# Expert projections of a routed tower: W1/W3 as stationary 128x128 chunks streamed per tile, instead of held in SBUF as the moving operand

### What does this kernel compute?

```
h   = patch embedding of x                      # 2048 x 128
h   = layernorm(h + attention(h))
tw  = routing weights, 2048 x 16, at most 4 experts of a token not zero
out = 0
for e in range(16):
    a   = silu(xf @ W1[e]) * (xf @ W3[e])       # W1, W3: 128 x 512
    out = out + tw[:, e:e+1] * (a @ W2[e])      # W2: 512 x 128
h   = layernorm(h + out)
```

### What was edited?

W1 and W3 of an expert are no longer held: for each tile, SyncE brings its expert's 128 x 1024 block (512 KB, rows of 4 KB) from DRAM into one of four fixed places, with a load two tiles ahead. The up-projection takes 128x128 chunks of that block as the stationary operand and the turned rows (128 columns) as the moving one, eight chunks a tile, so that the hidden block comes out with the hidden units on the partitions. The turn of the gated block, and ScalarE's copy of it, fall away; silu and product are of the same size. Only W2 (256 KB an expert) is loaded ahead. The results have four places instead of two and two PSUM banks instead of one. The step's order on TensorE is now: up-projection of tile i+1, turn of rows of tile i+2, down-projection of tile i. The convolution's input no longer shares memory with the weights. The seed addition to each sum is made twice.

```
-                    sp.dma_start(wall[:, e * WEXP:(e + 1) * WEXP], wexp[e]).then_inc(w_in, 16)
+                    sp.dma_start(wall[:, e * HC * D:(e + 1) * HC * D], wdown[e]).then_inc(w_in, 16)
...
+            def load_weights(i, w, experts):
+                e = sp.value_load(experts[0:1, bass.ds(i, 1)], min_val=0, max_val=E - 1)
+                sp.dma_start(wcur[w], wup[bass.ds(e * P, P), :]).then_inc(wc_in[w], 16)
...
             load_tile(0, 0, place_early)
             load_tile(1, 1, place_early)
+            load_weights(0, 0, expert_early)
+            load_weights(1, 1, expert_early)
...
                     sp.wait_ge(xt_ps, j * U + (u + 1))
                     load_tile(j * U + (u + 2), u % 2, table)
+                    load_weights(j * U + (u + 2), (u + 2) % U, experts)
...
-                pool.wait_ge(yw_ok, j * U + (u + 2))
-                pool.wait_ge(added[s], j * (8 * U) + (u // 2 * 16 + 16))
+                pool.wait_ge(yw_ok, j * U + (u + 3))
+                pool.wait_ge(added[s], j * (8 * U) + (u // 2 * 16 + 32))
...
-                    in_=yw[:, s, :], in_offset=None, bounds_check=TOKENS + P - 1,
+                    in_=yw[:, u, :], in_offset=None, bounds_check=TOKENS + P - 1,
...
-                nc.vector.tensor_tensor(gu[:, s, :, :].rearrange("p c t -> p (c t)"), act[:, s, :],
+                nc.vector.tensor_tensor(guT[:, s, :, :].rearrange("p c t -> p (c t)"), act[:, s, :],
                                         bank[2 * s + 1][:, :], ALU.mult).then_inc(gu_ok, 1)
...
-            def up(i, s, e):
+            def up(i, s, w, weights):
 
                 pe.wait_ge(xt_ok, i + 1)
-                T.matmul(bank[2 * s][:, :], xT[:, s, :], wall[:, bass.ds(e * WEXP, HID)], start=True, stop=True)
-                T.matmul(bank[2 * s + 1][:, :], xT[:, s, :], wall[:, bass.ds(e * WEXP + HID, HID)],
-                         start=True, stop=True).then_inc(up_ps, 1)
-
-            def hidden_transpose(i, s):
+                pe.wait_ge(wc_in[w], weights)
+                for c8 in range(2 * HC):
+                    last = T.matmul(bank[2 * s + c8 // HC][:, c8 % HC * P:(c8 % HC + 1) * P],
+                                    wcur[w][:, c8 * P:(c8 + 1) * P], xT[:, s, :], start=True, stop=True)
+                last.then_inc(up_ps, 1)
+
+            def down(i, s, e):
                 pe.wait_ge(gu_ok, i + 1)
                 for c4 in range(HC):
-                    last = T.transpose(bank[4 + s][:, c4 * P:(c4 + 1) * P], gu[:, s, c4, :], ident[:, :])
-                last.then_inc(gut_ps, 1)
-
-            def down(i, s, e):
-                pe.wait_ge(gut_ok, i + 1)
-                for c4 in range(HC):
-                    last = T.matmul(bank[6][:, 0:D], guT[:, s, c4, :],
-                                    wall[:, bass.ds(e * WEXP + 2 * HID + c4 * D, D)],
+                    last = T.matmul(bank[5 + s][:, 0:D], guT[:, s, c4, :],
+                                    wall[:, bass.ds(e * HC * D + c4 * D, D)],
                                     start=(c4 == 0), stop=(c4 == HC - 1))
                 last.then_inc(y_ps, 1)
```

More of the change, by code:

```diff
@@ L46 @@
 ROW = D + META
-WEXP = 2 * HID + HC * D
 MAXT = P
@@ L65, in build_program @@
 def build_program(nc, xmain, xrim, taps, wrim, conv_b, gamma, beta, dense_w, dense_b, wqkv_t,
-                  wo_t, wroute, broute, wexp,
+                  wo_t, wroute, broute, wdown, wup,
                   lists, sums_even, sums_odd, out):
@@ L87, in build_program @@
         ident = sb("ident", [P, P])
[L88 to L93, removed]
+        wall = sb("wall", [P, E * HC * D])
+        xcol = sb("xcol", [P, 2, CH, QT])
+        tapsum = sb("tapsum", [P, 5, 6, D])
         wconv = sb("wconv", [P, CH, D])
@@ L189, in build_program @@
         mark = sb("mark", [1, 1])
+        yseed = sb("yseed", [1, 2])
         waited = sb("waited", [1, 2])
@@ L201, in build_program @@
         xT = kblk[:, 1, 0:2 * P].rearrange("p (s d) -> p s d", s=2)
-        yw = kblk[:, 2, 0:2 * D].rearrange("p (s d) -> p s d", s=2)
+        yw = kblk[:, 2, :].rearrange("p (u d) -> p u d", u=U)
         filler = sb("filler", [P, ROW])
@@ L205, in build_program @@
         act = vblkT[:, 0:2, :]
-        gu = vblkT[:, 2:4, :].rearrange("p s (c t) -> p s c t", t=P)
-        guT = vblkT[:, 4:6, :].rearrange("p s (c t) -> p s c t", t=P)
-        ids = sb("ids", [P, 2], I32)
+        guT = vblkT[:, 2:4, :].rearrange("p s (c t) -> p s c t", t=P)
+        ids = sb("ids", [P, U], I32)
+        wcur = [a[:, 4 + 2 * h:6 + 2 * h, :].rearrange("p a t -> p (a t)") for h in range(2) for a in (kblk, vblkT)]
         warm = sb("warm", [P, 1])
@@ L284, in build_program @@
         ctxt_ps = sem("ctxt_ps")
+        wc_in = [sem(f"wc_in{s}") for s in range(U)]
         up_ps = sem("up_ps")
@@ L287, in build_program @@
         gu_ok = sem("gu_ok")
-        gut_ps = sem("gut_ps")
-        gut_ok = sem("gut_ok")
         y_ps = sem("y_ps")
@@ L383, in _, with loads @@
             sp.wait_ge(tail_row_ok, 1)
-            def loads(j, table, tiles=range(2, U + 2), tails_too=False):
+            def loads(j, table, experts, tiles=range(2, U + 2), tails_too=False):
                 for u in (t - 2 for t in tiles):
@@ L393, in _ @@
             with sp.Fori(0, EARLY_STEPS // U) as j:
-                loads(j, place_early, tails_too=True)
+                loads(j, place_early, expert_early, tails_too=True)
             sp.wait_ge(table_ok, 1)
@@ L399, in _ @@
             with sp.Fori(EARLY_STEPS // U, rest) as j:
-                loads(j, place_row)
-            loads(rest, place_row, range(2, U))
+                loads(j, place_row, expert_row)
+            loads(rest, place_row, expert_row, range(2, U))
             for a in range(2):
-                sp.wait_ge(added[a], rest * (8 * U) + (8 * U + 16))
+                sp.wait_ge(added[a], rest * (8 * U) + (8 * U + 32))
                 for h in range(4):
@@ L455, in _ @@
                     pool.wait_ge(zeroed, 48)
-                    for s in range(2):
+                    for n in range(4):
+                        s = n % 2
+                        if n > 1:
+                            pool.wait_ge(added[s], 16)
                         pool.indirect_dma_start(
@@ L477, in add_results @@
                 pool.indirect_dma_start(
-                    out=sums[s], out_offset=bass.IndirectOffsetOnAxis(ap=ids[:, s:s + 1].bitcast(U32), axis=0),
-                    in_=yw[:, s, :], in_offset=None, bounds_check=TOKENS + P - 1,
+                    out=sums[s], out_offset=bass.IndirectOffsetOnAxis(ap=ids[:, u:u + 1].bitcast(U32), axis=0),
+                    in_=yw[:, u, :], in_offset=None, bounds_check=TOKENS + P - 1,
                     compute_op=ALU.add).then_inc(added[s], 16)
@@ L625, in silu_of @@
                 ac.activation(act[:, s, :], bank[2 * s][:, :], ACT.Silu).then_inc(act_ok, 1)
[L627 to L630, removed]
             ac.wait_ge(tail_row_ok, 1)
@@ L636, in _ @@
             silu_of(0, 0)
-            silu_of(1, 1)
-            gut_of(0, 0)
             def hidden(j, last=False):
                 for u in range(U):
-                    if not last or u + 2 < U:
-                        silu_of(j * U + (u + 2), u % 2)
                     if not last or u + 1 < U:
-                        gut_of(j * U + (u + 1), 1 - u % 2)
+                        silu_of(j * U + (u + 1), 1 - u % 2)
             with ac.Fori(0, EARLY_STEPS // U) as j:
@@ L956, in _ @@
             gated(0, 0)
-            dve.wait_ge(up_ps, 1)
-            put_xt(2, 0)
-            gated(1, 1)
             dve.wait_ge(trow_ps, 2)
@@ L969, in _ @@
             nc.vector.tensor_copy(tmp4[:, 2:3], tile_no[:, :]).then_inc(table_ok, 1)
-            nc.vector.memset(tmp4[:, 3:4], 0.0).then_inc(yw_ok, 1)
+            for n in range(2):
+                nc.vector.memset(yseed[:, n:n + 1], 0.0).then_inc(yw_ok, 1)
             def results(j, experts, last=False):
@@ L975, in results @@
                     i = j * U + (u + 1)
-                    if not last or u + 3 < U:
-                        dve.wait_ge(up_ps, i + 1)
-                        put_xt(i + 2, 1 - s)
                     if not last or u + 2 < U:
-                        dve.wait_ge(gut_ps, i)
-                        gated(i + 1, s)
+                        dve.wait_ge(up_ps, i)
+                        put_xt(i + 1, s)
+                    if not last or u + 1 < U:
+                        gated(i, 1 - s)
                     e = dve.value_load(experts[0:1, bass.ds(j * U + u, 1)], min_val=0, max_val=E - 1)
@@ L985, in results @@
                     dve.wait_ge(added[s], j * (8 * U) + (u // 2 * 16 + 16))
-                    nc.vector.tensor_copy(ids[:, s:s + 1], meta[:, bass.ds((j * U + u) * META + E, 1)].bitcast(I32)
+                    nc.vector.tensor_copy(ids[:, u:u + 1], meta[:, bass.ds((j * U + u) * META + E, 1)].bitcast(I32)
                                           ).then_inc(ids_ok, 1)
```

(25 more changed lines are left out.)

### What did one profiled run look like?

One profiled execution on the slowest core, in us unless ns is written; L12 is line 12 of the kernel. 1 busy time (PEld: TensorE's weight loads), 2 busy tenths in 40 slices (PEclk: granted clock), 3 DMA queues, 4 the chain that ended last, 5 costly groups with the idle time before them and its releaser, 6 DMA issues.

```text
span 353.9 us, 6685 instructions
## 1 busy us (share of the span) xinstructions
PE 275.9 (78%) x1774; PEld 183.2 (52%) x1775; DVE 169.8 (48%) x644; ACT 112.6 (32%) x204; POOL 148.6 (42%) x169
## 2 busy tenths in 40 slices
PE   0488979988959986968957999999999999997100
PEld 0233357746737764755522666566666656665000
DVE  1323123386675963796815444344434435443065
ACT  1004326346517535321102323233333323323002
POOL 8100000000067437627777865454554464555320
PEclk9999998999998998999878999999999999999755
DMA  6999555166759322001053343323233232331532
GB/s 199 329 353 336 165 170 214 46 185 178 258 146 396 100 64 79 11 11 43 11 114 94 61 73 48 49 34 47 37 42 47 32 47 39 41 39 18 139 121 119
DMA packets 36742, 40.11 MB, mean 113 GB/s; under 512 B 11156, under 2 KB 30898, under 8 KB 36336
## 3 DMA queue, kind: packets, MB, share of 16 engines
q1 hardware_dynamic: 27040, 34.48, 31.7%
q0 software_dynamic: 8096, 4.97, 10.2%
q10 hardware_dynamic: 1584, 0.39, 0.5%
HBM read 27.99 MB, written 12.27 MB: 114 GB/s over the span
## 4 chain that ended last, share of the span: by engine, by line
PE 48%; SPq 13%; DMA 13%; DVE 8%; issue 7%; ACT 6%; POOL 4%; POOLq 0%; DVEq 0%
PE bank L1263 11%; PE bank L1264 9%; PE bank L1276 9%; SPq L331 6%; DMA wall<-in_xrim 5%; SPq L336 5%; PE bank L1270 5%; PE bank L1125 4%; PE bank L1045 3%; DMA vblkT<-vT 3%; POOL lists L444 3%; DMA sums_odd<-kblk,ids 2%; ACT vblk L568 2%; PE bank L1132 1%; PE bank L1255 1%
## 5 line engine op out<-in xcount | busy, mean ns | idle before, releaser
L444 POOL DMA_INDIRECT lists<-rows,idx x64 | 64.1, 1002 | 123.7 <-DVE idx L858 105.1
L625 ACT ACTIVATE vblkT<-bank 128x512 f32<-128x512 f32 x40 | 23.9, 598 | 106.5 <-PE bank L1264 106.5
L1263 PE MATMUL bank<-wall,kblk 128*128 x80 | 44.2, 635 | 7.7 <-DVE vblkT L932 5.5
L1276 PE MATMUL bank<-wall,vblkT 128*128 x320 | 42.5, 276 | 1.9 <-DVE kblk L989 1.9
L1045 PE MATMUL bank<-wall,wconv 128*128 128x512 f32 (+1 forms) x64 | 31.1, 632 | 15.1 <-DMA wall<-in_xmain 13.6
L1264 PE MATMUL bank<-wall,kblk 128*128 x80 | 41.7, 604 | 0.0
L1276 PEld LDWEIGHTS bank<-wall,vblkT 128*128 128x128 f32 x320 | 38.9, 192 | 2.3 <-issue 2.3
L928 DVE COPY kblk<-bank 128x128 f32<-128x128 f32 x40 | 11.7, 292 | 55.4 <-PE bank L1255 55.4
L477 POOL DMA_INDIRECT sums_even<-kblk,ids x20 | 31.3, 1563 | 10.4 <-DMA sums_odd<-kblk,ids 4.6
L477 POOL DMA_INDIRECT sums_odd<-kblk,ids x20 | 31.2, 1562 | 9.7 <-issue 8.6
L932 DVE TENSOR_TENSOR vblkT<-vblkT,bank 128x512 f32<-128x512 f32 x40 | 27.5, 687 | 11.9 <-ACT vblkT L625 11.9
(11 more groups left out here) (192 smaller groups left out, 361.6 us busy)
## 6 DMA issues: line engine op xcount, KB each, us to landing
wall<-in_wexp SPq DMA_DIRECT2D x16, 768.0 KB
wall<-in_xmain SPq DMA_DIRECT2D x3, 1536.0 KB, 9.8
kblk<-lists SPq DMA_DIRECT2D x40, 64.0 KB
wall<-in_taps SPq DMA_DIRECT2D x2, 960.0 KB, 8.2
wall<-in_xmain SPq DMA_DIRECT2D x2, 768.0 KB, 12.0
wall<-in_xrim SPq DMA_DIRECT2D x4, 384.0 KB, 12.5
sums_odd<-filler SPq DMA_DIRECT2D x1, 1088.0 KB, 5.5
kblk<-kT SPq DMA_DIRECT2D x32, 32.0 KB
```

What stands on the lines that cost most here:

```text
L444: pool.indirect_dma_start(out=lists, out_offset=bass.IndirectOffsetOnAxis(ap=idx[:, q, n:n + 1].bitcast(U32), axis=0), in_=rows[:, q * TPQ ...
L625: ac.activation(act[:, s, :], bank[2 * s][:, :], ACT.Silu).then_inc(act_ok, 1)
L1263: T.matmul(bank[2 * s][:, :], xT[:, s, :], wall[:, bass.ds(e * WEXP, HID)], start=True, stop=True)
L1276: last = T.matmul(bank[6][:, 0:D], guT[:, s, c4, :], wall[:, bass.ds(e * WEXP + 2 * HID + c4 * D, D)], start=(c4 == 0), stop=(c4 == HC - 1))
```

### How long did it take before?

| what | value |
|---|---|
| three timed runs | 359.01, 359.65, 359.77 us; median 359.65 |
| profiled execution | span 353.9 us (first to last instruction; no separate time of that execution is listed) |
| TensorE busy | 275.9 us, 78% of the span |
| GpSimd, VectorE, ScalarE busy | 42%, 48%, 32% |
| granted TensorE clock in the loop over the tiles | 1.00 of full speed |
| DMA moved | 40.11 MB, of which 27.99 MB read from HBM |

### What did the forecast say?

The prediction took TensorE as the loop's bound: about -15 us over 40 tiles, -2 for an earlier start, +1 for later first weights, -2 for less loaded ahead, summing to -18, near 342 us (333 to 353).

### Faster or slower?

Run time went up by 1.1%.

The changed kernel takes 363.06 us (median of 20 runs, 360.75 to 366.80), the kernel before 359.24 beside it. The ratio is 1.0114 (95% interval 1.0084 to 1.0144): about 4 us slower, where 342 us had been forecast. The ratio is of the fast runs alone, without those more than 1.5% above the fastest of their kernel. The profiled execution after spans 360.7 us, 6.8 more than the one before. For the changed kernel that execution took 362.5 us, 1.8 more than its span; the 353.9 us shown of before would by that be a run of about 355.7 (estimate), 3.5 under its median. So some 3 us of the 6.8 are of the executions and not of the change.

A forecast was written before the change was run, and what follows sets the result against it.

The forecast's parts named there:

- eight 128-column chunks run as the four old ones do: Loop on TensorE: twelve chunks at 0.89 us for four, 2.67, plus one turn of 0.11, make a tile 2.78 us.
- the loop gains 0.38 us on each of 40 tiles: Loop over the tiles: each tile 0.38 us shorter, all on the path, about 15 us over 40 tiles.
- the first weights cost about 1 us: Start of the loop: the first block of weights lands later than the first rows, about +1 us.
- the shorter chain of a tile gives 2: Start of the loop: a tile's shorter chain lets the loop get going some 2 us earlier.
- fewer weights loaded ahead would give 2 us in the stages before: Loading ahead, a stage of dense transfers: 8.4 MB fewer weights, put at -2 us.
- transfers of weights might hold up the additions: Loop: additions need 5.1 of 5.9 us a pair of tiles; one transfer of weights in front eats the slack.
- The DMA share did rise as forecast: Loop: weights fill all engines 1.6 us a tile; with 1.1 already there, 2.7 of 2.9 us taken.
- The way by which the kernel was to become slower, about 385 us: Loop: each addition waits behind two blocks of weights, 4.15 us a tile, kernel about 385 us; slower given 0.09.
- the steady loop would take 3.01 us a tile (3.39 less 0.38): Steady loop: TensorE stays the bound and a tile, 3.39 us before, takes 0.38 us less.

### Why was the forecast wrong?

The step that failed: the forecast took TensorE as the bound of all 40 tiles, so that each would take 0.38 us less, 15 us in all. The main cause: the weights that are now brought per tile made SyncE, which issues all loads, the bound of the first eight tiles, and stood in front of the first one. In the traces this cost 3.9 us ahead of tile 0's down-projection and 7.3 us from tile 0 to tile 8. Over tiles 8 to 39 the new form gained 6.5 us, so that tile 39 came 132.25 us behind tile 0 instead of 131.42: the 15 us did not come. When the first weights were asked for before the wait for the scattered rows, the fills (filler rows written behind the end of each expert's list) were moved from SyncE to ScalarE, and weights were asked for three tiles ahead, the kernel took 350.45 us, 0.9819 of the kernel before (0.9732 to 0.9905), against 1.0114 for the change as it was made.

- **That eight 128-column chunks run as the four old ones do, so that a tile is 2.78 us: right.** A tile that waits for nothing took 2.79 us in the changed kernel.
- **That the loop gains 0.38 us on each of 40 tiles: mis-sized, and wrong for the first eight.** A body of four tiles went from 13.57 to 12.50 us, 1.07 instead of 1.5; tiles 8 to 39 gained 0.21 us each (3.32 to 3.11). The first eight lost 7.3 us instead of gaining 3. The forecast took TensorE as the bound everywhere and never looked at SyncE, whose step (what it issues for one tile) in the early bodies, with two fills, already took 4.2 us before and takes 5.3 with one more load whose address comes from a table. Half of the bytes with the same transfers left this step at 5.5 us and tiles 0 to 7 at 29.52 us against 29.43, so up to there it is the issuing and not the data; tile 8 came 1.85 us sooner. With the fills alone taken from SyncE, tiles 0 to 7 fell from 29.43 to 23.46 us (24.16 before the change); only 2 us of that reached the end, since SyncE then waited 5.8 us for the last fills, now asked for late by ScalarE, before it went on to the later bodies.
- **That the first weights cost about 1 us, and the shorter chain of a tile gives 2: the start was mis-sized.** From the request of the first rows to tile 0's down-projection it took 20.30 us instead of 16.36. The first up-projection stood 4.77 us for its weights, which were asked for when the rows had come. After that wait and another for a table TensorE was granted a clock of 0.66 from 195 to 205 us (1.00 before the change), and of 0.51, the lower of its two levels of 1.2 and 2.4 GHz, in the first half of that: the products of the first two tiles took 3.58 and 3.78 us instead of 2.02. The kernel before had a slow start as well, 0.66 from 180 to 190 us behind a wait of 3.89 us for its first rows, but was at 1.00 from 190 us on. The Trainium skill, "TensorE: Matmul & The Clock Gate", section "Part 1: The HAM clock gate", says that the slow clock is the default state and activity releases it; the trace agrees, with 3.58 us behind the idle stretch and 1.95 to 2.05 in the busy loop. Asked for while the rows were still being scattered, the weights stood ready, tile 0's products took 2.05 us (tile 1's, behind the wait for the table, still 3.63), and the kernel 354.98 us, ratio 0.9966 (0.9930 to 1.0003): 1.5% less than the change as made.
- **That fewer weights loaded ahead would give 2 us in the stages before: not seen.** DMA's share from 40 to 80 and 80 to 120 us fell from 0.46 and 0.70 to 0.32 and 0.38, but the first rows were asked for at 180.35 us instead of 179.41. So no gain shows, and the transfers look to have been off the path; more is not shown, since in the other runs with less loaded ahead the same request came anywhere from 178.08 to 181.03 us.
- **That transfers of weights might hold up the additions: not seen.** The DMA share did rise as forecast, to 0.89, but GpSimd waited 38.5 us for results and 6.1 us for additions. The way by which the kernel was to become slower, about 385 us, did not come about; it became slower by another.
- **That the steady loop would take 3.01 us a tile (3.39 less 0.38), with TensorE its bound: 0.1 us too low, and the bound was SyncE there too.** A step of SyncE without fills or waits takes 2.92 us and 3.53 at the turn of a body, 12.3 us a body or 3.08 a tile, where TensorE's tile takes 2.79. Between 240 and 320 us SyncE waited 2.1 us for TensorE in the changed kernel and 34.6 us in the one before, and the changed kernel's chain of waits runs through SyncE's steps and a transfer of weights in each body. This is read from the traces; no run took a load out of SyncE's step in this loop. Asking for weights three tiles ahead and first in SyncE's step left the pace at 3.14 us a tile (362.89 us in all, ratio 1.0147), though the waits for weights were gone. Half of the bytes (W1's block brought alone and used twice) brought it to 3.05, and on top of the three edits named first, from 3.15 to 3.06 (344.89 us, ratio 0.9634). So the load of the DMA engines costs some 0.06 to 0.09 us a tile, by one trace each; among the five kernels with all of the bytes the same stretch read 3.09 to 3.17. With half of the bytes alone SyncE waited for nothing between 240 and 320 us, so that its issuing set that pace. In the runs with weights three tiles ahead TensorE stands 0.2 to 0.6 us ahead of up-projections with no releaser in the profile; how these waits hang together with SyncE's pace stays open.

Of the 6.8 us between the two profiled spans about 3 lie within the spread of the executions; the timed difference is about 4.

### What carries over to other kernels?

When data that was resident is to be brought per step, count the issuing engine as a stage of the pipeline: list what it issues in one step, with the distance between starts in the trace, and hold that against the step's new length; here a step of 5.3 us of issuing stood against 2.8 us of products, and even without the fills one of 2.9. Ask for the first block where its index is known, not where its companion data is asked for: two lines moved gave back about what the change had lost. And when one engine's work is handed to another to free it, look at who waits for the last piece of it.

### What did the runs show of the hardware that had not been expected?

A load on SyncE whose address comes from a table costs its issuing engine 1.2 us from the start of the transfer before it, against 0.55 us for one that reuses an address (223.14 after 221.93, and 221.93 after 221.36); between them lies a load of a register. The Trainium skill, "DMA: Bandwidth & Descriptors", section "Latency and other measured facts", lists about 600 ns as the floor of what it calls `tensor_load`. If that is this load, the trace agrees, with a difference of about 0.65 us between the two kinds of start; no run here times it alone.

Landing of a block in the loaded loop: 512 KB in 4.1 to 4.4 us, 256 KB in 2.8. Half of the bytes took away a third of the time, so that by these two about 1.3 us (estimate) do not depend on the size.

Stationary float32 chunks cost about as much as moving ones here: with a new 128x128 operand for every 128 columns, eight chunks of the up-projection ran in 1.79 us (269.41 to 271.20) where its two halves of 512 columns had taken 1.72, and an unhindered tile ran its twelve chunks and one turn in 2.79 us.
